# A twelve-layer perceiver on eight cores: latents masked by doubling, floors stored beside the key sums, state-space products redistributed

## The diff under test

In layer 0 the normed latents are copied a second time into columns 64 to 127 of their chunk, in place of zeros and the `padrow` product. The floors are written by ScalarE beside the key sums (`sf`), so that the maximum is a reduction over a pair. The maxima are bf16 and go through plain bf16 products. The order of loads, of ScalarE's and VectorE's first steps and of TensorE's fills changes, `max_T` and `max_bcast` are put between the key groups, and the last batch's subtraction and exponential are split in two parts. `dve_den` moves from layer 0 to layer 4. The eight blocks of state-space products go 1 to layer 5, 2 to layer 6 (behind its norm, ahead of its low halves) and 5 to layer 9 (before: 5, 0, 3). In layer 9 the scalings of the first tile go to ScalarE, the factor 1/H to a later copy, and the copy of the state-space kernel behind both tiles of the search.

```diff
+    sf = [late.take(4 * (NCH + 1)).rearrange("p (c h two) -> p c h two", h=2, two=2)[0:KP] for _ in range(3)]
-    mxp, mq = late.take(P)[0:KP], late.take(1)
+    mxp, mq = late.take(2 * P, BF16)[0:KP, 0:P], late.take(4, BF16)[:, 0:1]
+    LAST = (slice(0, 7), slice(7, NCH + 1))
...
 def sp(e):
         load_rows(e, 0)
+        e.wait_ge(setup["x_in"].sem, setup["x_in"](16))
         load_T(e, 0)
+        e.wait_ge(rows_in[0].sem, 16)
+        load_rows(e, 1)
         e.dma_start(g.w["l0x"][:, first:], ...)
-        load_rows(e, 1)
+        e.wait_ge(f["l0_mask"].sem, f["l0_mask"](1))
+        load_mask(e, 0)
+        e.wait_ge(std_in[0].sem, 16)
         load_rows(e, 2)
-        e.wait_ge(std_in[0].sem, 16)
         load_T(e, 1)
...
+            if b >= 2 and b + RB - 2 < B:
+                e.wait_ge(f["o_mm"].sem, f["o_mm"](b - 1))
+                load_rows(e, b + RB - 2)
             if 1 <= b <= 3:
                 ...                      # weights l0a, l0f, l1x
-            if b >= 2 and b + RB - 2 < B:
-                e.wait_ge(f["o_mm"].sem, f["o_mm"](b - 1))
-                load_rows(e, b + RB - 2)
...
 def pool(e):
-        p.memset(latT, 0.0).then_inc(f["l0_lat_zero"].sem, 1)
         own_context()
         key_fold(0)
+        own_low()
         scaled(0)
...
 def key_sums(b):
-            ln(v.tensor_reduce(ksum, ksq[b % 2].rearrange("p c (h d) -> p c h d", h=2)[:, :, :, 0:32], AX.X, ALU.add))
-            v.tensor_tensor(ksum, ksum, floor[b % 3][:, :, None].to_broadcast([KP, NCH + 1, 2]), ALU.max).then_inc(f["k_sum"].sem, 1)
+            ln(v.tensor_reduce(sf[b % 3][:, :, :, 0], ksq[b % 2].rearrange("p c (h d) -> p c h d", h=2)[:, :, :, 0:32], AX.X, ALU.add))
+            v.tensor_reduce(ksum, sf[b % 3], AX.X, ALU.max).then_inc(f["k_sum"].sem, 1)
...
 # VectorE: variances(1) split around q_max, row_stats(2) behind F, variances(3) behind scores(0)
-                g.s4["dve_den"](e)           # now behind the norm of layer 4
-        v.tensor_tensor(t, t, mrow[:, None, :].to_broadcast([KP, NCH + 1, P]), ALU.subtract).then_inc(f["s_last"].sem, 1)
+        for part in LAST:
+            n = part.stop - part.start
+            v.tensor_tensor(t[:, part, :], t[:, part, :], mrow[:, None, :].to_broadcast([KP, n, P]), ALU.subtract).then_inc(f["s_last"].sem, 1)
...
 def deviations(b):
-            a.activation(floor[b % 3][:, 0:NCH], lnv, ACT.Exp, bias=lnfloor[0:KP, :])
+            a.activation(sf[b % 3][:, 0:NCH, :, 1], lnv[:, :, None].to_broadcast([KP, NCH, 2]), ACT.Exp, bias=lnfloor[0:KP, :])
...
 # ScalarE, opening
-        e.wait_ge(f["l0_mask"].sem, f["l0_mask"](1))
-        load_mask(e, 0)
-        deviations(1)
+        a.activation(latT[:, :, S:], latT[:, :, 0:S], ACT.Copy).then_inc(f["l0_lat2"].sem, 1)
         ...                                  # q_inv
+        e.wait_ge(f["l0_mask"].sem, f["l0_mask"](1))
+        deviations(1)
         ...                                  # squares(0), deviations_T(1), F
+        inverses(0)
         deviations(2)
-        inverses(0)
-        deviations_T(2)
         ...                                  # squares(1)
+        deviations_T(2)
...
 # TensorE
-        fill_early(2)
+        fill_early(1)
-        keys(0, fill_early)
+        fill_early(1)
+        keys(0, {2: lambda: fill_early(1)})
-                    t.matmul(o, latT[:, b, :], wlat[:, b, :], start=True, stop=False)
-                    m = t.matmul(o, padrow, g.ones[0:1, :], start=False, stop=True)
+                    m = t.matmul(o, latT[:, b, :], wlat[:, b, :], start=True, stop=True)
-            t.transpose(misc[:, 0:KP], mxp, g.ident[0:KP, 0:KP]).then_inc(f["s_maxT"].sem, 1)
+            t.matmul(misc[:, 0:KP], mxp, g.ident_bf[0:KP, 0:KP], start=True, stop=True).then_inc(f["s_maxT"].sem, 1)
-            t.matmul(misc[0:KP, P:2 * P], mq.to_broadcast([P, KP]), g.ident, start=True, stop=True).then_inc(f["s_mb"].sem, 1)
+            t.matmul(misc[0:KP, P:2 * P], mq.to_broadcast([P, KP]), g.ident_bf, start=True, stop=True).then_inc(f["s_mb"].sem, 1)
-        deviations_T(2)
-        keys(1, fill_early)
+        keys(1, {2: lambda: fill_early(1)})
+        deviations_T(2)
         for b in range(B):
             ...                              # deviations_T(b + 3), scores(b + 1)
             if b == 0:
-                deviations_T(3)
+                fill_early(1)
-            max_T(b)
             if b + 2 < B:
-                keys(b + 2)
-            max_bcast(b)
+                keys(b + 2, {1: first_maxima, 3: lambda: max_bcast(b)})   # first_maxima: max_T(b)
+            else:
+                ...                          # max_T, values(0), max_bcast as before
             if b >= 1:
                 weighted(b - 1)
+            else:
+                fill_early(2)
...
 # layer 6, GpSimd
+        if layer == 6:
+            e.wait_ge(ln1["ready"].sem, ln1["ready"](1))
+            g.s4["pool_products"](e, range(1, 3))
 # layer 5, GpSimd
-        g.s4["pool_products"](e, range(0, 5))
+        g.s4["pool_products"](e, range(0, 1))
 # layer 9, GpSimd
-        g.s4["pool_products"](e, range(5, 8))
+        g.s4["pool_products"](e, range(3, 8))
 # layer 9, ScalarE
             if k == 0:
-                e.wait_ge(f["k_copied"].sem, f["k_copied"](len(SPANS) * NTL))
-                e.wait_ge(g.s4["done"].sem, g.s4["done"](1))
-                s.activation(KERNEL, g.s4k, ACT.Copy).then_inc(f["k_kernel"].sem, 1)
+                e.wait_ge(f["k_inv"].sem, f["k_inv"](1))
+                ln(s.activation(sel[0], g.fold, ACT.Copy, scale=zi[0]))
+                s.activation(unsel[0], sel[0], ACT.Copy, scale=-1.0).then_inc(f["k_sel_act"].sem, 1)
+        e.wait_ge(g.s4["done"].sem, g.s4["done"](1))
+        s.activation(KERNEL, g.s4k, ACT.Copy).then_inc(f["k_kernel"].sem, 1)
 # layer 9, VectorE
                 if k == 1 and r == 0:
-                    finish(0)
+                    inverse_sum(0).then_inc(f["k_inv"].sem, 1)
...
-        finish(1)
+        ln(inverse_sum(1))
+        v.tensor_scalar(sel[1], g.fold, zi[1], None, ALU.mult)
+        v.tensor_scalar(unsel[1], g.fold, zi[1], -1.0, ALU.mult, ALU.mult).then_inc(f["k_sel_dve"].sem, 1)
+        e.wait_ge(f["k_kernel"].sem, f["k_kernel"](1))
...
-        v.tensor_copy(c1, g.ps[0:DC, 6, 0:S]).then_inc(f["k_c1_sb"].sem, 1)
+        v.tensor_scalar(c1, g.ps[0:DC, 6, 0:S], 1.0 / H, None, ALU.mult).then_inc(f["k_c1_sb"].sem, 1)
```

More of the change, by code:

```diff
@@ L230, in pool_late @@
         ln(p.memset(g.cT_hi[96:97, :], 1.0))
-        ln(p.tensor_copy(g.ident_bf, g.ident))
         ln(p.tensor_copy(g.tmask, g.t8))
@@ L348, in layer_l0_cross @@
     stats, mv = late.take(6 * NCH)[0:KP], late.take(2 * NCH)[0:KP]
-    floor = [late.take(NCH + 1)[0:KP] for _ in range(3)]
+    sf = [late.take(4 * (NCH + 1)).rearrange("p (c h two) -> p c h two", h=2, two=2)[0:KP] for _ in range(3)]
     lnfloor = late.take(1)
@@ L355, in layer_l0_cross @@
     kinv = [late.take(2 * (NCH + 1)).rearrange("p (c h) -> p c h", h=2)[0:KP] for _ in range(2)]
-    mxp, mq = late.take(P)[0:KP], late.take(1)
+    mxp, mq = late.take(2 * P, BF16)[0:KP, 0:P], late.take(4, BF16)[:, 0:1]
+    late.take(1)
     mrow = late.take(P)[0:KP]
@@ L359, in layer_l0_cross @@
     zsel, zlat = late.take(S), late.take(CW)
-    padrow = late.take(KP)[0:1]
     maskf = tmp.take(KEYS)[0:B]
@@ L369, in layer_l0_cross @@
     first_norm = layernorm(g, g.x, lat, nt=NT, out_T=latT[:, :, 0:S], gain=g.col("l0x_gl"), shift=g.col("l0x_bl"), bank=4, again=True, between=lambda e: (row_stats(e, 0), row_variances(e, 0)))
-    f = flags(g, l0_own=1, l0_zero=1, l0_pool_w=1, l0_w_late=16, l0_lat_zero=1, l0_mask=1, l0_bo=1,
+    f = flags(g, l0_own=1, l0_zero=1, l0_pool_w=1, l0_w_late=16, l0_mask=1, l0_bo=1,
               c_var=B, c_std=B, c_stdT=B, c_stdT_sb=B, c_scaled=B, k_mm=NKS * B, k_sq=NKS * B, k_fold=B, k_sum=B, k_inv=B,
-              s_mm=NGS * B, s_ready=NGS * B, s_max=B, s_maxT=B, s_mq=B, s_mb=B, s_mrow=B, s_shift=B - 1, s_last=1, s_p=B, o_mm=B, o_sb=B)
+              s_mm=NGS * B, s_ready=NGS * B, s_max=B, s_maxT=B, s_mq=B, s_mb=B, s_mrow=B, s_shift=B - 1, s_last=2, s_p=B + 1, o_mm=B, o_sb=B)
     f = steps(g, f, rows_T="l0_wT l0_latT", products="q_mm q_ss l0_F l0_F_lat l0_o0 l0_o1 l0_o2 l0_y1 l0_y2", dve_step="q_max q_ready l0_F_dve l0_norm0 l0_norm1 l0_norm2",
-              act_step="l0_wmean l0_wcentred l0_w_act q_sq l0_latr q_inv l0_F_act")
+              act_step="l0_wmean l0_wcentred l0_w_act q_sq l0_latr l0_lat2 q_inv l0_F_act")
     f.update(flags(g, x_done=1))
@@ L464, in pool @@
         ln(p.memset(wall[DC:DC + 2, :, :], 1.0))
-        ln(p.memset(padrow, MASKED))
         for i in range(3):
-            ln(p.memset(floor[i][:, LAT:LAT + 1], 64.0e-16))
+            ln(p.memset(sf[i][:, LAT, :, 1], 64.0e-16))
         ln(p.memset(lnfloor, LN_FLOOR))
-        p.memset(padrow[:, 0:S], 0.0).then_inc(f["l0_zero"].sem, 1)
+        p.tensor_copy(g.ident_bf, g.ident).then_inc(f["l0_zero"].sem, 1)
```

(70 more changed lines are left out.)

4 lines of the change are left out of this document (removed).

## What the kernel has to compute

```python
# layer 0: keys are the 1601 context rows (96 wide) and the 64 latents; 2 heads
kv   = layernorm(ctx) @ Wkv      joined with      layernorm(x) @ Wlkv
q, k = rmsnorm(q) * gq, rmsnorm(k) * gk          # norm = max(|k|, eps)
x    = x + softmax(mask(q @ k.T)) @ v @ Wo + bo
# layer 9: cross-attention with top-32 keys, then a state-space filter
topv, topi = top_k(scores, 32); attn = scatter(softmax(topv)); c = mean_heads(attn) @ V
x1 = layernorm(x) * (1 + gate * scale_in(c)) + gate * shift_in(c)
K  = 2 * Re(sum_n dC[d, n] * exp(dtA[d, n] * l))     # the state-space kernel, l = 0..63
y  = causal_conv(x1, K) + x1 * D_skip                # then a gelu feed-forward and a norm
```

## The kernel as it stood

| | before |
|---|---|
| median of 3 runs (lowest to highest) | 445.43 us (444.63 to 455.31) |
| the profiled execution's own time | 446.02 us |
| its span (slowest core; all cores) | 444.0 us (439.7 to 444.0) |
| PE, PEld busy | 391.5 us (88%), 276.3 us (62%) |
| DVE, ACT, POOL busy | 292.2 us (66%), 192.9 us (43%), 222.5 us (50%) |
| chain that ended last, by engine | PE 52%, DVE 28%, ACT 8%, DMA 4%, issue 4% |

### Its profile

One profiled execution on the slowest core, in us unless ns is written; L12 is line 12 of the kernel. 1 busy time (PEld: TensorE's weight loads), 2 busy tenths in 40 slices (PEclk: granted clock), 3 DMA queues, 4 the chain that ended last, 5 costly groups with the idle time before them and its releaser, 6 DMA issues.

```text
span 444.0 us, 7721 instructions; the slowest of 8 cores (439.7 to 444.0 us)
## 1 busy us (share of the span) xinstructions
PE 391.5 (88%) x2910; PEld 276.3 (62%) x2930; DVE 292.2 (66%) x733; ACT 192.9 (43%) x397; POOL 222.5 (50%) x248
## 2 busy tenths in 40 slices
PE   2898999999889897999999998989998836898887
PEld 1577999898745543578886464678874313674444
DVE  2988998889868865565634524756346499936463
ACT  3544454442438744275561443465643341114531
POOL 6955978778590030044446999954332169302000
PEclk9999999999999996999999999999999977999999
DMA  6747866000000000989300000000004000460000
GB/s 154 221 119 226 247 190 224 3 3 1 0 1 0 0 2 0 326 289 321 142 1 3 0 1 1 0 1 1 1 0 156 0 0 1 139 241 0 1 2 3
DMA packets 5798, 33.59 MB, mean 76 GB/s; under 512 B 1233, under 2 KB 2050, under 8 KB 4994
## 3 DMA queue, kind: packets, MB, share of 16 engines
q1 hardware_dynamic: 4992, 32.97, 23.2%
q10 hardware_dynamic: 770, 0.13, 0.2%
HBM read 32.96 MB, written 0.03 MB: 74 GB/s over the span
## 4 chain that ended last, share of the span: by engine, by line
PE 52%; DVE 28%; ACT 8%; DMA 4%; issue 4%; POOL 1%; SPq 1%; ACTq 0%; DVEq 0%; POOLq 0%
PE banks L245 6%; DMA room<-in_ctx_rows 4%; DVE room L2613 3%; PE banks L800 3%; PE banks L865 3%; DVE room L2608 3%; PE banks L1611 3%; PE banks L1627 2%; PE banks L1631 2%; PE banks L1628 2%; PE banks L839 2%; PE banks L1612 2%; PE banks L1613 2%; PE banks L1590 2%; PE banks L1902 2%
## 5 line engine op out<-in xcount | busy, mean ns | idle before, releaser
L245 PE MATMUL banks<-ctx_hi 128*128 128x512 bf16 x390 | 101.7, 392 | 13.0 <-DVE room L2613 11.0
L1429 POOL TENSOR_TENSOR room<-room 128x768 bf16<-128x768 f32 (+1 forms) x24 | 40.6, 1693 | 65.9 <-ACT room L1468 39.9
L245 PEld LDWEIGHTS banks<-ctx_hi 128*128 128x128 bf16 x410 | 39.8, 104 | 51.2 <-issue 15.6
L1491 DVE TENSOR_REDUCE room<-banks 128x1 f32<-128x512 f32 x64 | 34.8, 584 | 20.7 <-PE banks L1590 20.1
L1467 ACT ACTIVATE room<-banks 128x768 bf16<-128x768 f32 (+1 forms) x32 | 27.7, 865 | 29.4 <-PE banks L1613 25.8
L506 POOL TENSOR_TENSOR room<-room 128x1792 f32<-128x1792 f32 x7 | 23.5, 3358 | 14.5 <-ACT room L696 14.5
L1611 PE MATMUL banks<-room,ctxT_hi 97*128 97x256 bf16 x104 | 28.5, 274 | 0.0
L1612 PE MATMUL banks<-room,ctxT_hi 96*128 96x256 bf16 x104 | 28.4, 273 | 0.0
L1613 PE MATMUL banks<-room,ctxT_lo 96*128 96x256 bf16 x104 | 28.1, 270 | 0.0
L1468 ACT ACTIVATE room<-banks 128x768 f32<-128x768 f32 (+1 forms) x32 | 27.5, 860 | 0.0
L589 DVE TENSOR_REDUCE room<-room 128x128 f32<-128x1792 f32 x8 | 26.6, 3328 | 0.3
(11 more groups left out here) (583 smaller groups left out, 904.7 us busy)
## 6 DMA issues: line engine op xcount, KB each, us to landing
room<-in_moe SPq DMA_DIRECT2D x1, 6144.0 KB, 31.5
room<-in_ctx_rows SPq DMA_DIRECT2D x9, 637.0 KB, 6.8
room<-in_ctx_T SPq DMA_DIRECT2D x8, 624.0 KB, 6.5
room<-in_moe SPq DMA_DIRECT2D x1, 4100.0 KB, 15.8
room<-in_l1s SPq DMA_DIRECT2D x1, 2048.0 KB, 9.8
room<-in_l1x SPq DMA_DIRECT2D x1, 1920.0 KB, 12.2
room<-in_l2x SPq DMA_DIRECT2D x1, 1920.0 KB, 35.5
room<-in_moe_b SPq DMA_DIRECT2D x1, 1024.0 KB, 6.8
```

Source lines behind the costliest of these rows:

```text
L245: g.nc.tensor.matmul(g.ps[:, bank, :], rows[:, 0:P], rows[:, 0:BANK], start=True, stop=True)
L1429: eng.tensor_tensor(pl[k % 3][:, 0:n, :], pf[k % 2][:, 0:n, :], ph[k % 3][:, 0:n, :], ALU.subtract).then_inc(sem, 1)
L1491: v.tensor_reduce(pm[:, u // 4, u % 4:u % 4 + 1], unit_bank(b, u)[:, 0:n], AX.X, ALU.max).then_inc(f["x_red"].sem, 1)
```

## On the chip

Change in run time: -1.4%.

| | before | after |
|---|---|---|
| median (lowest to highest) | 445.43 us (444.63 to 455.31) | 439.07 us (437.88 to 439.94) |
| the profiled execution's own time | 446.02 us | 437.88 us |
| its span, slowest core | 444.0 us | 436.1 us |
| PE busy | 391.5 us (88%) | 390.9 us (90%) |
| DVE, ACT, POOL busy | 292.2, 192.9, 222.5 us | 285.9, 194.3, 222.1 us |

The ratio is 0.9861 with a 95% interval of 0.983 to 0.9893: 6.2 us less (4.8 to 7.6); the medians themselves differ by 6.4 us.

The account below looks back on a forecast made before the run. TensorE and VectorE were taken to share the bound in the opening cross-attention. The terms 5 + 1.8 + 0.5 + 1.7 + 0.5 made 9.5 us, of which 8.5 was kept: 437.0 us, range 432.5 to 442.5.

Parts of the forecast that it names:

- layer 0 was given 7.3 us: Layer 0: 5 us from the batch loop, 1.8 us at the layer's end, 0.5 us from the reordered opening.
- the other two layers were given 2.2 us: Third cross-attention (layer 6) 1.7 us, search (layer 9) 0.5 us after giving back about half of 0.9 us.
- both engines must lose: Layer 0 batches: only what TensorE (0.7 us) and VectorE (0.9 us) both lose counts; about 5 us over seven batches.
- The opening: Start of layer 0: DMA issue leaves ScalarE ahead of the squares, a copy and three fills are added; 0.5 us gained.
- way to the other side: Fills and interleaved maxima stall the opening, GpSimd's five products delay last selection and taps: 11 us lost, 9.5 won, 447 us.
- The floor comparison: Layer 0 batches, VectorE: a 1.14 us two-input operation becomes a reduction of some 0.25 us, saving 0.9 us per batch.
- The end of layer 0: Last batch's subtraction and exponential, 2.04 and 1.70 us in series, are halved and overlapped: 1.8 us gained.
- a start of GpSimd 2.25 us late: Layer 6: with two products behind the norm instead of five, GpSimd should be free for its low half: 1.7 us gained.
- half of 0.9 us was to be given back: Layer 9 search: a scaling and its neighbour leave the chain, 0.9 us; the state-space kernel's later end may return half.

## Looking back

### Why the prediction was right in sign and too high in size

The change made the kernel 6.2 us faster (ratio 0.9861; medians 445.43 and 439.07 us); 8.5 us had been forecast, to 437.0 us. The main cause is layer 0, whose last addition comes 4.5 us earlier at the median of the cores: there TensorE's chain lost 0.74 us per batch (10.88 to 10.14 us from scores to scores), and VectorE's shorter floor comparison and the new place of the maxima let the rest of the loop follow. With layer 0 alone put back the kernel still gained 3.35 us, which is layers 6 and 9. The total came near because two errors had opposite signs: layer 0 was given 7.3 us and gave 4.5, the other two layers were given 2.2 us and gave 3.2.

**Removed work in the loop: the mechanism was right, the count was wrong.** It was said that both engines must lose for the time to fall, some 0.7 us per batch over seven batches, 5 us. The loop from the third to the eighth maximum over keys went from 51.2 to 47.3 us: 3.9 us in five periods, and not evenly. On the cores that lost no clock and waited less than 0.6 us for context rows it went from 50.99 to 46.99 us, 1.1 us of it between the third and the fifth maximum and 2.9 us between the fifth and the eighth. On such cores this part was 2.2 us longer with the mask product alone put back, 1.0 us with the two-input floor alone, and 1.0 us with the maxima back outside the key groups, where TensorE waited 0.84 us for VectorE's maximum in the second batch. Together that is 4.3 us, about the 4.0 us that the loop gained, so in sum these three account for it. They act in different places: the 1.1 us between the third and the fifth maximum came back with none of them (0.14 us at most), and what gave it is not isolated. The bf16 form of the maxima was not tried alone. The mask product cost more than its own row: with it back a batch took 10.75 us on TensorE, 0.61 us more, of which 0.41 us is the product and 0.20 us the key products behind it. Between the third and the fifth maximum TensorE had slack (0.14 us longer with the product back) and VectorE none: after the change it ran there without a gap, from 48.8 to 79.8 us on core 4.

**The first two batches gave nothing at the median.** The third maximum started at 56.2 us before and at 56.4 us after. The prediction took seven equal batches from a period that it had read late in the layer. In the first batches steps in series set the time: with the old order of the opening and the clock kept, the third batch waited for 3.36 us and 2.12 us on GpSimd in a row. With the new order VectorE ran from 28.8 us to past 43 us without a gap, because the statistics of the fourth batch now stand ahead of the first maximum. Its timeline on core 4 after the change:

```profile
28.79 2.09 DVE L583 TENSOR_TENSOR room<-banks,room 128x1024 f32<-128x1024 f32 x2
30.80 2.16 DVE L389 BATCH_NORM_STATS2 room<-room 128x6 f32<-128x96 f32 x13
33.00 0.97 DVE L398 BATCH_NORM_AGGREGATE room<-room 128x2 f32<-128x6 f32 x13
34.01 3.28 DVE L590 TENSOR_REDUCE room<-room 128x128 bf16<-128x1792 f32 x1
```

On this core and one other it paid: their third maximum started at 54.55 and 54.77 us. Four cores waited 1.2 to 1.6 us for context rows at about 41 us and reached it at 56.6 to 57.4 us; the last two had a granted clock of 0.57 between 40 and 44 us and reached it at 56.0 and 56.2 us. So part of the work taken from the first batches did come off, and was given back on six of eight cores.

**The opening was taken as a gain of 0.5 us and is neutral at the median.** The first maximum starts 2.1 us later (32.53 to 34.61 us). With the old opening put back it started 2.3 us earlier again, and the layer ended no earlier: at 120.39 us when the three filling products went with it, at 119.59 us when they stayed, against 119.71 us. Behind the even median stand two sizes that the prediction did not have: 1.7 us gained on cores whose rows and clock were in time (117.69 against 119.36 us with the old opening and its fills kept), and the waits for rows near 41 us, which no core had with the old order. As the slowest core sets the kernel's time, a gain on two of eight cores does not show in it. The prediction's way to the other side was that the fills stall TensorE; in this kernel they help to hold its clock. Without them the granted clock was 0.50 between 44 and 48 us on five of eight cores, and on one of these the scores of a batch took 5.79 us instead of 3.07 us. That the lower level is the default and activity releases it is the rule of the Trainium skill (TensorE: Matmul & The Clock Gate, Part 1: The HAM clock gate); the pair of runs agrees, five of eight cores at 0.50 without the fills and seven of eight at 1.00 with them.

**The floor comparison was priced from its slowest case.** 0.9 us per batch came from one row of 1.14 us. On the same core the eight operations before took 0.19 us three times, 0.66 us once and 1.11 to 1.13 us four times; against the reduction's 0.21 us the mean saving is 0.5 us, not 0.9 us. Each of the five long ones ended 0.04 or 0.05 us after a pass of GpSimd, as here:

```profile
48.61 2.27 POOL L492 TENSOR_TENSOR room<-room 128x1248 f32<-128x1248 f32 x1
49.80 1.13 DVE L551 TENSOR_TENSOR room<-room 128x28 f32<-128x28 f32 x1
```

The Trainium skill (SBUF — State Buffer, section Who interferes with whom) has the rule, that a VectorE instruction with two SBUF inputs contends with a GpSimd instruction that reads SBUF; the two lengths, 0.19 and 1.13 us, agree.

**The end of layer 0 was mis-sized: 1.8 us forecast, 0.85 us measured.** It was said that halving subtraction and exponential lets the last weighted sums start 1.8 us sooner. From the eighth maximum to the end of the layer it took 16.9 us before and 16.0 us after. The pipelined pair is off the chain, but the weighted sums of the seventh batch (3.6 us) and ScalarE's emptying of the only accumulator bank (0.6 us) stand there instead. The saving of a chain counts only as far as the next chain beside it, and this one was 0.85 us shorter. That it is the bank was read from the chain and was not tried. The mask product has a part in it too: with it alone put back the end took 16.6 us.

**Layers 6 and 9 were forecast at 2.2 us and gave 3.2 us.** In layer 6 a start of GpSimd 2.25 us late was priced at 1.7 us; it was worth 2.2 us (62.36 to 60.18 us), since VectorE's first low half, 2.55 us beside the late GpSimd, fell to 0.95 us as well. In layer 9 half of 0.9 us was to be given back to GpSimd's later products. It gave 1.0 us: GpSimd's part is complete at 384.12 us, and VectorE needs it at 392.47 us.

### What to carry to other kernels

A saving per round is worth the number of rounds in which that engine is the bound: read the period at both ends of the loop before multiplying, since the rounds in which a pipeline fills can be set by latencies in series. When two overlapped operations are shortened, look for what runs beside them, such as the previous round's use of the same accumulator bank. A two-input VectorE operation beside a busy GpSimd has more than one price, here 0.19 to 1.13 us, and the mean of all its instances is the one to multiply. And compare like cores with like: medians over all cores made three separate savings add up to 6.1 us out of 3.9, undisturbed cores make them 4.3 out of 4.0.

### What was not expected of the hardware

A VectorE operation on 28 columns took 0.19 or 1.13 us in the same loop, by its place against GpSimd: begun during one of GpSimd's passes of 2.3 us it ended with the pass. Three filling products of 512 fp32 columns, about 1 us each beside 10 us batches, went with whether TensorE stayed at the upper clock level: without them it stood at 0.50 for 4 us on five of eight cores and a batch's scores took 1.6 to 2.7 us more. They are not the only way to hold it: the kernel before had none of the three, but the mask products and fp32 transpositions in TensorE's stream, and kept 1.00 on seven of eight cores. Even with them the full change lost clock in this place on three cores (0.57 on two of them between 40 and 44 us, 0.73 on one between 48 and 52 us), and the kernel before on one (0.70 between 44 and 48 us). This is one part of why the cores of one execution differed in the end of this layer by up to 4.9 us (117.59 to 122.52 us). The other part was the arrival of context rows: after the change VectorE waited 1.6 to 3.5 us in all for them on four cores, which ended the layer at 120.2 to 122.5 us, and 0.3 us or less on the rest, which ended it at 117.6 to 119.2 us.
